# A two-layer decoder kernel: the last layer normalisation carried out by GpSimd group by group inside the second attention

**Profiler page.** How to read it: one execution, slowest core, us unless ns; L and a number is a source line. 1 busy time by engine, 2 the same in 40 slices (tenths; PEclk the granted TensorE clock), 3 DMA queues, 4 the chain that set the end, 5 groups by cost and what they waited for, 6 DMA issues and landing times.

```text
span 937.3 us, 13230 instructions
## 1 busy us (share of the span) xinstructions
PE 830.3 (89%) x5437; PEld 526.5 (56%) x5437; DVE 490.0 (52%) x1047; ACT 373.8 (40%) x603; POOL 118.5 (13%) x137
## 2 busy tenths in 40 slices
PE   5999898999999799998789999999999999832936
PEld 3444357766666554447654867784576666531415
DVE  5032987777776402212222223272477787487775
ACT  3445723465656231110114111113266566542653
POOL 4920022130000000000013010310022000000000
PEclk9999999899999999999899999999999999965978
DMA  9000442000000200000022000000000000000002
GB/s 322 13 0 1 175 184 67 1 2 2 2 1 2 91 0 1 0 1 0 1 68 91 1 1 0 6 1 1 11 2 2 1 2 2 1 0 1 1 1 90
DMA packets 15901, 26.94 MB, mean 29 GB/s; under 512 B 1120, under 2 KB 12000, under 8 KB 15072
## 3 DMA queue, kind: packets, MB, share of 16 engines
q1 hardware_dynamic: 15328, 25.94, 7.9%
q0 software_dynamic: 512, 0.13, 0.1%
HBM read 23.88 MB, written 2.10 MB: 28 GB/s over the span
## 4 chain that ended last, share of the span: by engine, by line
PE 79%; DVE 14%; ACT 3%; issue 2%; DMA 0%; DVEq 0%; POOL 0%; SPq 0%; ACTq 0%
PE ps L1238 12%; PE ps L1150 10%; PE ps L1304 9%; PE ps L1249 7%; PE ps L1345 6%; PE ps L1160 6%; PE ps L1233 6%; PE ps L1327 5%; PE ps L1265 3%; PE ps L1243 2%; DVE stats L624 2%; DVE arena L690 2%; PE ps L1143 2%; PE ps L1488 2%; PE ps L1287 2%
## 5 line engine op out<-in xcount | busy, mean ns | idle before, releaser
L713 DVE TENSOR_REDUCE arena<-ps 128x2 f32<-128x512 f32 x256 | 165.0, 687 | 87.6 <-PE ps L1233 87.4
L508 ACT ACTIVATE xn<-ps 128x512 f32<-128x512 f32 x256 | 138.6, 597 | 113.1 <-PE ps L1238 113.1
L1233 PE MATMUL ps<-arena 32*128 32x256 f32 x896 | 148.4, 415 | 1.6 <-DVE arena L713 1.5
L1238 PE MATMUL ps<-arena 32*128 32x256 f32 x896 | 128.3, 403 | 0.0
L1150 PE MATMUL ps<-arena,wA 128*128 128x512 f32 x256 | 112.8, 601 | 1.4 <-ACT arena L491 1.4
L1233 PEld LDWEIGHTS ps<-arena 32*128 32x128 f32 x896 | 98.9, 192 | 12.6 <-DVE arena L713 7.0
L1238 PEld LDWEIGHTS ps<-arena 32*128 32x128 f32 x896 | 85.3, 186 | 30.3 <-ACT xn L508 20.3
L1150 PEld LDWEIGHTS ps<-arena,wA 128*128 128x128 f32 x256 | 49.4, 195 | 61.6 <-issue 60.0
L1304 PE MATMUL ps<-arena,wB 128*128 128x512 f32 x192 | 82.6, 592 | 0.0
L1249 PE MATMUL ps<-xn,arena 128*32 128x256 f32 x1024 | 68.5, 385 | 0.0
L1345 PE MATMUL ps<-arena,wB 128*128 128x512 f32 x128 | 60.1, 604 | 2.2 <-ACT arena L491 2.2
(11 more groups left out here) (221 smaller groups left out, 1205.4 us busy)
## 6 DMA issues: line engine op xcount, KB each, us to landing
arena<-in_ctx_k SPq DMA_DIRECT2D x2, 2048.0 KB, 7.6
arena<-in_ctx_v SPq DMA_DIRECT2D x2, 2048.0 KB, 12.6
x<-in_x SPq DMA_DIRECT2D x4, 512.0 KB, 5.6
wA<-in_w_rglru SPq DMA_DIRECT2D x1, 2048.0 KB, 12.0
arena<-in_ctx_T SPq DMA_DIRECT2D x1, 2048.0 KB, 7.5
xn<-in_w SPq DMA_DIRECT2D x2, 1024.0 KB, 6.2
out_x<-x SPq DMA_DIRECT2D x4, 512.0 KB, 3.5
wB<-in_w_gate_up SPq DMA_DIRECT2D x1, 1536.0 KB, 12.0
```

The source lines that it names most:

```text
L508: nc.scalar.activation(probs[:, u % 2, :, h % 4, :], ps[:, bank, :].rearrange("p (k q) -> p k q", k=2), ACT.Exp, scale=DH ** -0.5 if n els ...
L713: nc.vector.tensor_reduce(A["m"][:, h // 8, :, h // 4 % 2, HP * (h % 4) + R_MAX], ps[:, bank, :].rearrange("p (q k) -> p q k", q=2), AX.X, ...
L1233: last = nc.tensor.matmul(ps[:, bank, qt * S:(qt + 1) * S], q[:, qt * P:(qt + 1) * P], k, start=True, stop=True)
L1238: last = nc.tensor.matmul(ps[:, bank, kt * S:(kt + 1) * S], k[:, kt * P:(kt + 1) * P], q, start=True, stop=True)
```

**Timings so far.**

- time, median of 3 runs: 939.21 us (938.78 to 941.55)
- the profiled execution: 939.19 us, span 937.3 us
- TensorE, VectorE, ScalarE, GpSimd busy over the span: 89%, 52%, 40%, 13%
- busy from 770 to 800 us (inside the second attention), of 30.00 us: PE 30.00, DVE 22.79, ACT 18.03, POOL 0.00
- busy from 810 to 820 us (its end), of 10.00 us: PE 8.32, DVE 1.96, ACT 5.45, POOL 0.00
- busy from 840 to 850 us, of 10.00 us: PE 0.56, DVE 9.11, ACT 2.94, POOL 0.00
- the 64 matmul records of the matrix powers (L1287), four powers of two forms: 316.5 to 334.4 us
- granted TensorE clock, 700 to 820 us, then 820 to 830 us: 1.00, 0.59

**Computes.**

```python
x = x + _L1_xattn_ref(_layernorm(x), ctx, mask, q_w, q_b, kv_w, kv_b, proj_w, proj_b)
x = x + _L1_ffn_ref(_layernorm(x), ln_g, ln_b, w1, w2)

def _L1_ffn_ref(x, ln_g, ln_b, w1, w2):
    h = _layernorm(x, ln_g, ln_b)       # a normalisation of the normalised x, with gain and bias
    h = _qlinear(h, w1)
    h = gelu(h)
    return _qlinear(h, w2)

def _quant_act_int8(x):                 # in _qlinear, for the activations
    amax = max(quantile(abs(x), 0.995), EPS)     # over all 2048 x 256 values of h
    s = 127 / amax
    return clip(round(x * s), -128, 127) / s
```

**Change tried.** The statistics and inverse roots stay where they were. For the first three groups GpSimd now goes on, as soon as a group's root is there, to normalise (four operations of 256 columns), multiply by the gain and add the bias (one operation of 1024 columns each) into `h5`, which moves to other slots of the arena. ScalarE takes absolute values, two tiles at a time, into a buffer of eight tiles (`h5_abs_at`): two pairs behind XT of blocks 3 and of 5 each, and pairs 4 and 5 behind the last exponential. VectorE takes the eight largest of groups 0 and 1 behind OT of block 6, of group 2 behind OT of block 7. Behind the attention VectorE treats the last group alone, in eight fused operations of 256 columns, two to a tile. TensorE transposes `h5` itself, so ScalarE's copies need no gain and bias. The candidates of the first quantile move from `xn` to the arena. And the fourth matrix power is computed and copied in one form rather than two.

```diff
--- before.py
+++ after.py
@@ -251,10 +251,11 @@
         proj_w = wB[:, 2560:3072].rearrange("p (k m) -> p k m", k=KD)
 
         h5T, g1 = feat(0), slots(1, 4)
-        h5 = slots(1).rearrange("p (t d) -> p t d", t=NT)
+        h5 = slots(5, 2)[:, 1024:5120].rearrange("p (t d) -> p t d", t=NT)
+        h5_abs_at = wA_f[:, 2048:4096].rearrange("p (t d) -> p t d", t=2 * TG)
         ln_rows = wB[:, 0:2 * D].rearrange("p (r d) -> p r d", r=2)
         xn_f = xn[:, :, :].rearrange("p t d -> p (t d)")
-        CANDS = [xn_f[:, 0:TOK * KD // CHUNK[0] * TOP], xn_f[:, 0:TOK * 8 // CHUNK[1] * TOP]]
+        CANDS = [slots(6)[:, 1024:1024 + TOK * KD // CHUNK[0] * TOP], xn_f[:, 0:TOK * 8 // CHUNK[1] * TOP]]
         numbers, sel, signs = rows[:, 0, 0:FINE + 3], rows[:, 1, 0:80], rows[:, 1, 80:84]
         J0, J1 = numbers[:, 0:FINE], numbers[:, 1:1 + FINE]
         HALF_W = numbers[:, FINE + 1:FINE + 3]
@@ -311,8 +312,8 @@
             sem(n) for n in ("h5_done", "wsum_part", "wsum_mm", "gamma_step", "wtern_step", "f1_mm", "f1_gelu", "f2_mm", "out_stored"))
         QT = [{k: sem(f"{k}_{n}") for k in ("hits", "counted", "search", "scale_step", "quant_step",
                                              "z", "parts", "act_asked", "act_parts", "summed", "flag_set")} for n in (0, 1)]
-        ln_rows_loaded, h5_step, h5_abs, h5_top, tm_mm, tm_top, rounded = (
-            sem(n) for n in ("ln_rows_loaded", "h5_step", "h5_abs", "h5_top", "tm_mm", "tm_top", "rounded"))
+        ln_rows_loaded, h5_pool, h5_half, h5_step, h5_abs, h5_top, tm_mm, tm_top, rounded = (
+            sem(n) for n in ("ln_rows_loaded", "h5_pool", "h5_half", "h5_step", "h5_abs", "h5_top", "tm_mm", "tm_top", "rounded"))
 
         block = es.enter_context(nc.Block())
 
@@ -375,15 +376,19 @@
             nc.gpsimd.memset(round_c[:, :], ROUND).then_inc(consts_set, 1)
             pool.wait_ge(consts_set, 4)
 
+            def rootsof(n, g):
+
+                i = n * NG + g
+                tl = slice(TG * g, TG * (g + 1))
+                pool.wait_ge(ln_aggr, i + 1)
+                nc.gpsimd.tensor_scalar(rstd[:, tl], mv[:, tl, 1], EPS, None, ALU.add).then_inc(ln_veps, 1)
+                pool.wait_ge(ln_veps, i + 1)
+                nc.gpsimd.tensor_tensor(rstd[:, tl], rstd[:, tl], mhalf[:, :], ALU.pow).then_inc(ln_rstd, 1)
+
             def norm_scale(n):
 
                 for g in range(NG):
-                    i = n * NG + g
-                    tl = slice(TG * g, TG * (g + 1))
-                    pool.wait_ge(ln_aggr, i + 1)
-                    nc.gpsimd.tensor_scalar(rstd[:, tl], mv[:, tl, 1], EPS, None, ALU.add).then_inc(ln_veps, 1)
-                    pool.wait_ge(ln_veps, i + 1)
-                    nc.gpsimd.tensor_tensor(rstd[:, tl], rstd[:, tl], mhalf[:, :], ALU.pow).then_inc(ln_rstd, 1)
+                    rootsof(n, g)
 
             def bias_row(n, r, count):
                 for g in range(NG):
@@ -438,7 +443,19 @@
             pool.wait_ge(fin_mm, 6)
             nc.gpsimd.memset(slots(5)[:, 0:1024], 0.0).then_inc(m_zero, 1)
             late_bias_row(4, R_PROJ, att[1]["P2_done"], 8)
-            norm_scale(5)
+            pool.wait_ge(ln_rows_loaded, 16)
+            for g in range(NG):
+                rootsof(5, g)
+                if g < NG - 1:
+                    tl = slice(TG * g, TG * (g + 1))
+                    pool.wait_ge(ln_rstd, 5 * NG + g + 1)
+                    for t in range(TG * g, TG * (g + 1)):
+                        last = nc.gpsimd.tensor_scalar(h5[:, t, :], x[:, t, :], mv[:, t, 0:1], rstd[:, t:t + 1], ALU.subtract, ALU.mult)
+                    last.then_inc(h5_pool, 1)
+                    pool.wait_ge(h5_pool, 2 * g + 1)
+                    nc.gpsimd.tensor_tensor(h5[:, tl, :], h5[:, tl, :], ln_rows[:, 0, :].unsqueeze(1).broadcast_to([P, TG, D]), ALU.mult).then_inc(h5_pool, 1)
+                    pool.wait_ge(h5_pool, 2 * g + 2)
+                    nc.gpsimd.tensor_tensor(h5[:, tl, :], h5[:, tl, :], ln_rows[:, 1, :].unsqueeze(1).broadcast_to([P, TG, D]), ALU.add).then_inc(h5_step, 2)
 
         @block.scalar
         def _(act):
@@ -496,6 +513,14 @@
                 for c in range(0, HG, 2):
                     at = HG * (g % 2) + c
                     nc.scalar.activation(ATT[0]["q"][:, c:c + 2, tok(g)], ps[:, at:at + 2, :], ACT.Copy).then_inc(q_done[0], 1)
+
+            def absolute(p):
+
+                at = 2 * p % (2 * TG)
+                act.wait_ge(h5_step, p + 1)
+                if p >= TG:
+                    act.wait_ge(h5_top, p - TG + 1)
+                nc.scalar.activation(h5_abs_at[:, at:at + 2, :], h5[:, 2 * p:2 * p + 2, :], ACT.Abs).then_inc(h5_abs, 1)
 
             def attention(n):
                 s, A = att[n], ATT[n]
@@ -507,6 +532,9 @@
                             act.wait_ge(s["z_filled"], ORDER["O", (u - 2) // HG, (u - 2) % HG][0] + 1)
                         nc.scalar.activation(probs[:, u % 2, :, h % 4, :], ps[:, bank, :].rearrange("p (k q) -> p k q", k=2), ACT.Exp,
                                              scale=DH ** -0.5 if n else 1.0).then_inc(s["P2_done"], 1)
+                        if n and (b, h) == (NB - 1, H - 1):
+                            absolute(4)
+                            absolute(5)
                     elif kind == "O":
                         act.wait_ge(s["z_filled"], i + 1)
                         if b >= 2:
@@ -515,12 +543,16 @@
                     elif kind == "XT":
                         act.wait_ge(s["z_filled"], i + 1)
                         nc.scalar.activation(A["xoT"][:, b % 2, :, :], ps[:, bank, :].rearrange("p (k t) -> p k t", k=KD), ACT.Copy).then_inc(s["XT_done"], 1)
+                        if n and b in (3, 5):
+                            absolute(b - 3)
+                            absolute(b - 2)
 
             attention(0)
 
             for i in range(4):
                 act.wait_ge(pow_mm, i + 1)
-                nc.scalar.activation(powers[:, (A2, A4, A8, A16)[i], :, :, :].rearrange("p f k m -> p f (k m)"), pair(i), ACT.Copy).then_inc(pow_done, 1)
+                forms = 2 if i < 3 else 1
+                nc.scalar.activation(powers[:, (A2, A4, A8, A16)[i], 0:forms, :, :].rearrange("p f k m -> p f (k m)"), ps[:, 2 * i:2 * i + forms, :], ACT.Copy).then_inc(pow_done, 1)
             for g in range(NG):
                 transposed(2, xn2T, xnT_done, g)
             for m in range(6):
@@ -568,15 +600,10 @@
             attention(1)
 
             for g in range(NG):
-                act.wait_ge(tr_done, 5 * NG + g + 1)
-                for m in range(KD):
-                    last = nc.scalar.activation(h5T[:, m, tok(g)], ps[:, 2 * g + m, :], ACT.Identity,
-                                                bias=cols[:, C_LNB + m:C_LNB + m + 1], scale=cols[:, C_LNG + m:C_LNG + m + 1])
-                last.then_inc(h5_done, 1)
-            for g in range(NG):
-                tl = slice(TG * g, TG * (g + 1))
-                act.wait_ge(h5_step, NG + g + 1)
-                nc.scalar.activation(h5[:, tl, :], h5[:, tl, :], ACT.Abs).then_inc(h5_abs, 1)
+                if g == NG - 1:
+                    absolute(2 * g)
+                    absolute(2 * g + 1)
+                transposed(5, h5T, h5_done, g)
             def sign_counts(n, rnd):
 
                 q, W = QT[n], CANDS[n].shape[1]
@@ -698,6 +725,31 @@
                                                op0=ALU.mult, op1=ALU.add).then_inc(mid_sum, 1)
             layer_norm(1, residual(0, ld_mm, lambda g: 2 * g + 2))
 
+            def last_affine(g):
+
+                dve.wait_ge(ln_aggr, 5 * NG + g + 1)
+                for t in range(TG * g, TG * (g + 1)):
+                    last = nc.vector.scalar_tensor_tensor(out=h5[:, t, :], in0=x[:, t, :], scalar=mv[:, t, 0:1], in1=ln_rows[:, 0, :],
+                                                          op0=ALU.subtract, op1=ALU.mult)
+                last.then_inc(h5_half, 1)
+                dve.wait_ge(h5_half, 1)
+                dve.wait_ge(ln_rstd, 5 * NG + g + 1)
+                for t in range(TG * g, TG * (g + 1)):
+                    last = nc.vector.scalar_tensor_tensor(out=h5[:, t, :], in0=h5[:, t, :], scalar=rstd[:, t:t + 1], in1=ln_rows[:, 1, :],
+                                                          op0=ALU.mult, op1=ALU.add)
+                    if t % 2:
+                        last.then_inc(h5_step, 1)
+
+            def tops(g):
+
+                for p in (2 * g, 2 * g + 1):
+                    dve.wait_ge(h5_abs, p + 1)
+                    for t in (2 * p, 2 * p + 1):
+                        for c in range(D // CHUNK[0]):
+                            i = (t * (D // CHUNK[0]) + c) * TOP
+                            last = nc.vector.max(CANDS[0][:, i:i + TOP], h5_abs_at[:, t % (2 * TG), c * CHUNK[0]:(c + 1) * CHUNK[0]])
+                    last.then_inc(h5_top, 1)
+
             def attention(n, pre, norm):
 
                 s, A = att[n], ATT[n]
@@ -724,6 +776,11 @@
```

(45 more changed lines are left out.)

**Outcome.** Faster: a run takes 1.1% less time than it did.

In the runs that timed both kernels the changed kernel took 931.15 us (median of six, 928.62 to 933.61) and the kernel before 941.64 us (six, 938.78 to 942.12): a ratio of 0.989, 95% interval 0.9865 to 0.9916, so 10.5 us by the medians where 14.8 us were forecast. The profiled execution of the changed kernel took 933.13 us, span 931.2 us.

A forecast was written before the change was run, and what follows sets the result against it. VectorE was taken to bound the kernel behind the second attention. Gains of 14.6 and 1.6 us (dropped form), less 0.7 and 0.7 us for delays inside the attention, gave 14.8 us, so 924.4 us, range 921.5 to 928.5.

The forecast's parts named there:

- main term: Behind the second attention: with only one group left there, the search starts near 832.6 us, 14.6 us gained.
- The last group behind the attention: After the attention: second fused pass ends near 829.9 us, eight transposes 1.5 us, copy about 1.05 us, maxima beside them.
- GpSimd's pace: Group 2 after its root: four 256-column operations at 0.7 us, two of 1024 at 2.35 us, ending near 813.9 us.
- the term for group 2: Attention's end: ScalarE asks at 814.9 us, after GpSimd ends; two absolute values delay the last evictions of O 0.7 us.
- sign of a slower end: Attention's end: about 942 us if GpSimd needed over 24 us for a group instead of 9, since ScalarE waits for group 2.
- The disturbance inside the attention: Inside the attention: absolute values behind XT may delay some exponentials, 0.5 to 1 us.
- The dropped form of the fourth power: Matrix powers: dropping it saves an eighth of their 18 us less the waits in them, about 1.6 us.

**Why the prediction was right in its main term and wrong in its sum.**

The main cause of the gain is what the forecast named: work that VectorE did alone behind the second attention was moved into the attention, and the time from the last addition to `x` to the start of the quantile search fell from 23.2 to 8.8 us. That is 14.4 us, where 14.6 were forecast. Runs with only part of the change bear it out: with the move alone, both forms of the fourth power kept, the kernel took 927.26 us against 940.55 for the kernel before beside it, 13.3 us less; with the dropped form alone it took 941.39 us. But the kernel gained only 10.5 us (941.64 to 931.15 us; ratio 0.989, interval 0.9865 to 0.9916), and the forecast time of 924.4 us, with a range up to 928.5 us, lay below it.

- **The last group behind the attention: right in size, with some luck in the path.** The tokens are handled in four groups, 0 to 3; only group 3 is left behind the attention. The forecast put eight fused operations of VectorE beside GpSimd's root, then transposes, a copy and eight maxima, and had the search start 8.7 us after the last addition. It was 8.8 us. But the forecast ended on the last transposes and their copy, 1.5 and 1.05 us, with the maxima done beside them; measured they took 1.06 and 1.01 us and the copy ended at 840.27 us, and what ended last were the maxima (838.88 us and 1.65 us more). They waited for ScalarE's absolute values of the last group, which the forecast did not count: these began at 838.22 us, behind copies of the earlier groups, whose 24 transposes had taken 4.75 us, close to the pace read from the kernel before.

- **GpSimd's pace: wrong, and with it the term for group 2.** The forecast took 0.7 us for each normalisation of 256 columns, from GpSimd's additions of that size. The new operation, with two scalars per partition and two steps of arithmetic, took 1.21 us (group 2), four of them 4.84 us. GpSimd ended group 2 11.2 us after its root began, not 9.0; that was 1.2 us after ScalarE had asked for it behind its last exponential. Wait and absolute values together lengthened the attention's end by 1.9 us, not the 0.7 us forecast: 22.6 us between GpSimd's roots of groups 2 and 3 against 20.7 us when the absolute values were moved behind the last eviction, both at full granted clock. With that edit alone the changed kernel took 927.81 us against 930.13 us without it; their intervals overlap. The forecast's sign of a slower end was off too: with ScalarE asking 10 us after the root, 24 us for the group give by its own terms about 924.4 + (24 - 10) = 938 us, not 942.

- **The disturbance inside the attention: smaller than forecast.** The forecast set 0.5 to 1 us aside. From GpSimd's root of group 0 to that of group 2 it took 72.98 us after and 72.71 us before, so the GpSimd work and four absolute values of ScalarE cost 0.3 us.

- **The dropped form of the fourth power: the step that failed.** Some 500 us ahead of the attention's end the kernel computes four powers of a matrix in two forms each, and the change drops one form of the fourth. The forecast counted the saved matmuls at 1.6 us. They were saved: 19.8 us from the first power matmul to the next stage instead of 21.6. But it took for granted that what follows keeps its length. Behind the powers the granted clock was at its lower level for longer: from 440 to 460 us, where TensorE takes up work again after a gap of 4.5 us, its mean was 0.83 instead of 0.91, and from 540 to 550 us, behind a gap of 0.9 us, 0.83 instead of 1.00. In the two stages there the time grew from 175.2 to 176.5 us and from 102.5 to 103.8 us in the first pair of traces.

  Applied alone to the kernel before, the dropped form left it at 941.39 us against 940.55 (ratio 1.0009, interval 0.9993 to 1.0025). With the form still dropped and as many useless matmuls added to the first power, the two stages took 175.4 and 102.5 us again. So it is TensorE's time ahead of the first of the two gaps that decides, not the form that was dropped. From 540 to 550 us the clock was 0.83 in all four traces without those matmuls and 1.00 in all four with them.

  The gap's place in the span does not decide it: with the dropped form alone in the kernel before the gap there ended at 540.5 us, in the kernel before at 540.4 us. What goes with it in all eight traces is where the clock's changes fall against the work. Read in stretches of half a microsecond, the clock fell 1.0 to 1.5 us before TensorE's first operation behind the gap of 4.5 us in the four traces without those matmuls, and 0.4 to 0.7 us after it in the four with them; in the former it stayed low twice as long, and fell once more 1.7 to 1.9 us behind the gap of 0.9 us. So the work moved, by the matmuls that it lost, against changes of the clock that keep their own time; this is worked out from the traces, which don't show the chip's reason.

  The Trainium skill says on its page "TensorE: Matmul & The Clock Gate", in the part on the clock gate, that the chip's look at TensorE's activity is "free-running" and does not restart with the kernel, so that the same kernel can find the change of clock at different places. These traces agree in that equal gaps had different clocks (0.83 and 1.00 from 540 to 550 us), but the two traces of the changed kernel found the same clock behind that gap, though one began the powers 3.2 us later. What may account for it: in seven of the eight traces the clock's last rise ahead of the powers, near 175 us, came 143.0 to 143.3 us before the first power matmul (140.2 us in the eighth), so the work kept its distance from the clock's changes although it began anywhere from 316.5 to 319.0 us.

- **The sum of what was missed.** The first pair of traces gives 14.4 us behind the attention, less 1.8 at its end, 0.3 inside it and 0.5 between search and end; the powers add 1.8 and the clock takes 2.6. That leaves 11.0 us, beside 10.5 measured. The forecast had 14.8; 2.6 us of the difference is the clock and 1.1 the wait for GpSimd. The absolute time was off by a further 2.4 us, since it was built on a median of 939.21 us from three runs, and six runs gave 941.64. The 1.8 us at the end hold about as much lower clock on both sides: at full clock the stretch between the roots took 20.7 us in the kernel before with one form and 22.6 us with group 2's wait, 1.0 us less in either case.

Two things stay open. When both misses were undone together, the absolute values late and both forms computed, the kernel took 927.29 us, not the 924.4 to 924.9 that adding their gains would give: the clock was 0.66 from 820 to 830 us, at the attention's end, where it was 1.00 with the absolute values late and one form. So a wait that is removed can be taken back by the clock, but what decides it there wasn't tried. And five of the six profiles of changed kernels had a lower clock from 110 to 130 us, where none of their edits act, and started the powers 1.6 to 4.8 us late; the sixth, and both profiles without the move out of the tail, had not. Whether that is more than chance wasn't tried either.

**What to carry to other kernels.**

Work taken out of a serial tail was worth here what its chain showed, and the tail's new length could be built from durations to a few tenths; count every engine's work in it, since the path that ended last was another than the one forecast. Where an engine that was off the path is given a deadline, price its operation by the form (number of scalars and arithmetic steps) and not by the size alone, and put what waits for it behind every step of the consumer that others need. A saving of one or two microseconds on TensorE can be lost to the granted clock behind its next gaps, as it was here; compare the stage lengths of a kernel with that edit alone before counting it.

**What the runs showed of the hardware that was not expected.**

- GpSimd: a `tensor_scalar` of 128x256 f32 with two per-partition scalars took 1.21 us in every group, all inside the attention; a `tensor_tensor` of the same size took 0.73 us in the mean of 48, and 2.35 to 2.36 us for 1024 columns, inside the attention as outside it.
- VectorE and GpSimd side by side: in the 10 us from 740 us GpSimd was busy for 8.87 us and VectorE for 7.83, TensorE without a gap at a clock of 1.00; VectorE's pairs of reductions from PSUM took 1.28 to 1.29 us there and in the 10 us behind, where GpSimd was idle. All of VectorE's operations in that stretch read PSUM, so it shows nothing of two engines that both read only SBUF.
- TensorE's clock fell to its lower level (a mean of 0.83 over 10 us) behind a gap of only 0.9 us near 540 us, in the four traces without eight of the matmuls some 200 us earlier, and in none of the four with them.
